# Fine expert weights one step later, and row sums between the second norm's statistics and its moments

## The diff under test

In the lists of VectorE and of the DMA queue the fine weights of expert e move from step e + 2 to step e + 3; the coarse weights stay in step e + 2 on ScalarE. The moments of the second norm are cut out of the function that adds the residual, and are called after the row sums of the softmax, directly ahead of the root and the shift; these in turn move ahead of the first norm's moments of later blocks.

```diff
             for i in range(NB + 2):
-                e = i - SPLIT_FROM
+                e = i - SPLIT_FROM - 1
                 if 0 <= e < E:
                     sp.wait_ge(w_lo_set, e + 1)
                     sp.dma_start(split_w[e].bitcast(fp32), w_split[e % 2][:].rearrange("p s k -> p (s k)").bitcast(fp32)).then_inc(w_stored[e % 2], 16)
...
                 if b == GROUPS[r][-1]:
                     settle(last)
-                    if r >= 2:
-                        dve.wait_ge(xn2_set, GROUPS[r - 2][-1] + 1)
-                    settle(moments(stats2, n, mean2[r % 2][:, 0:n], var_eps2[r % 2][:, 0:n]))
+
+            def second_moments(r):
+                n = len(GROUPS[r]) * TI
+                if r >= 2:
+                    dve.wait_ge(xn2_set, GROUPS[r - 2][-1] + 1)
+                settle(moments(stats2, n, mean2[r % 2][:, 0:n], var_eps2[r % 2][:, 0:n]))
...
                     settle(DVE.reduce_sum(row_sum[:], probs[:], axis=X))
                     DVE.reciprocal(row_scale[:], row_sum[:]).then_inc(scale_set, 1)
+                if 0 <= i - 2 < NB and i - 2 == GROUPS[GROUP_OF[i - 2]][-1]:
+                    second_moments(GROUP_OF[i - 2])
+                    second_shift(GROUP_OF[i - 2])
                 for k, step in NORM_STEP.items():
                     if step == i:
                         for c in FIRST_NORMS[k]:
                             first_moments(c)
-                if 0 <= i - 2 < NB and i - 2 == GROUPS[GROUP_OF[i - 2]][-1]:
-                    second_shift(GROUP_OF[i - 2])
                 for r in ROUTE_OF[i]:
                     route_on(r)
...
-                e = i - SPLIT_FROM
+                e = i - SPLIT_FROM - 1
                 if 0 <= e < E:
                     dve.wait_ge(w_hi_set, e + 1)
                     DVE.tensor_tensor(w_split[e % 2][:, 1, :], w_raw[e % 2][:], w_split[e % 2][:, 0, :].bitcast(fp32),
```

## The computation

```python
# attention: one 64 x 64 adjacency for all graphs
n = layernorm(x)
e = leaky_relu((n @ W1) @ (n @ W2).T, 0.2)      # per graph
a = softmax(where(adj > 0, e, -1e12))
x = x + relu(a @ (n @ W3))

# experts: 8 of them, hidden size 341, the best 2 per token
n = layernorm(x)
p = softmax(n @ router_w.T)
gates = top2(p) / (sum(top2(p)) + 1e-9)
y = einsum(silu(n @ w1[e].T) * (n @ w3[e].T), w2[e])
x = x + sum over e of gates[e] * y[e]
```

## Baseline

| what | value |
|---|---|
| time, median of 3 runs | 663.21 us (661.94 to 664.76) |
| time of the profiled execution | 663.8 us |
| span of its trace | 662.0 us |
| TensorE busy | 460.1 us (70%) |
| VectorE busy | 416.7 us (63%) |
| ScalarE busy | 314.4 us (47%) |
| GpSimd busy | 390.5 us (59%) |
| GpSimd scatter of the first phase | 128 transfers, 126.0 us busy |
| GpSimd adds to the output | 156 transfers, 248.9 us busy |

### Profiler output for the unedited kernel

How to read it: one execution, slowest core, us unless ns; L and a number is a source line. 1 busy time by engine, 2 the same in 40 slices (tenths; PEclk the granted TensorE clock), 3 DMA queues, 4 the chain that set the end, 5 groups by cost and what they waited for, 6 DMA issues and landing times.

```text
span 662.0 us, 8200 instructions
## 1 busy us (share of the span) xinstructions
PE 460.1 (70%) x2123; PEld 349.7 (53%) x2123; DVE 416.7 (63%) x1243; ACT 314.4 (47%) x653; POOL 390.5 (59%) x315
## 2 busy tenths in 40 slices
PE   4566657575768642103988899999989998997930
PEld 3455546363556531102666576766666676775720
DVE  4857755857778768710766576767767666773730
ACT  3455457465765723001544455555545554553520
POOL 4310540172765747771077787878778787687855
PEclk9766667666777755555999999999999999998975
DMA  8503536342221212236367787968879797787623
GB/s 213 153 18 108 194 102 190 112 173 103 81 72 58 69 41 64 101 135 244 121 171 194 197 200 196 214 177 203 197 210 207 192 202 193 185 185 204 107 25 27
DMA packets 59598, 96.62 MB, mean 146 GB/s; under 512 B 7072, under 2 KB 44320, under 8 KB 53536
## 3 DMA queue, kind: packets, MB, share of 16 engines
q1 hardware_dynamic: 32992, 77.34, 35.4%
q0 software_dynamic: 26560, 18.76, 19.5%
HBM read 61.75 MB, written 34.33 MB: 145 GB/s over the span
## 4 chain that ended last, share of the span: by engine, by line
POOL 31%; issue 18%; DMA 14%; DVE 14%; PE 11%; ACT 11%; SPq 1%; POOLq 0%; ACTq 0%; DVEq 0%
POOL out_dram L829 23%; DMA out_dram<-y_row,xt 12%; POOL sorted_rows L804 7%; ACT xn L416 3%; ACT rows L403 3%; PE ps L270 2%; DVE stats L535 2%; PE ps L271 1%; PE ps L272 1%; PE ps L311 1%; ACT w L472 1%; DVE low L650 1%; ACT att L458 1%; ACT rows L409 1%; PE ps L314 1%
## 5 line engine op out<-in xcount | busy, mean ns | idle before, releaser
L829 POOL DMA_INDIRECT out_dram<-y_row,xt x156 | 248.9, 1595 | 108.2 <-issue 45.2
L804 POOL DMA_INDIRECT sorted_rows<-rows,where x128 | 126.0, 985 | 134.5 <-DVEq L629 97.6
L496 ACT ACTIVATE act<-ps 128x512 f32<-128x512 f32 (+1 forms) x117 | 69.8, 596 | 156.3 <-PE ps L272 156.3
L742 DVE TENSOR_TENSOR hid<-ps,act 128x512 f32<-128x512 f32 (+1 forms) x117 | 80.7, 690 | 99.9 <-PE ps L272 99.6
L270 PE MATMUL ps<-x_hi,w 128*128 128x512 f32 (+1 forms) x234 | 99.7, 426 | 1.8 <-DMA w<-split_w 1.8
L272 PE MATMUL ps<-x_hi,w 128*128 128x512 f32 (+1 forms) x234 | 93.1, 398 | 0.0
L271 PE MATMUL ps<-x_lo,w 128*128 128x512 f32 (+1 forms) x234 | 92.8, 396 | 0.0
L724 DVE TENSOR_TENSOR hid_lo<-hid,hid_hi 128x512 fp32r<-128x512 f32 (+1 forms) x117 | 80.3, 687 | 9.3 <-ACT hid_hi L483 9.3
L483 ACT ACTIVATE hid_hi<-hid 128x512 fp32r<-128x512 f32 (+1 forms) x117 | 72.7, 623 | 0.0
L270 PE MATMUL ps<-hid_hi,w 128*128 128x512 f32 (+1 forms) x117 | 49.6, 424 | 21.4 <-ACT y_sb L488 21.4
L346 PE MATMUL ps<-ident,xt 128*128 128x128 f32 x156 | 24.8, 283 | 45.2 <-DMA xt<-sorted_rows 45.2
(11 more groups left out here) (142 smaller groups left out, 795.3 us busy)
## 6 DMA issues: line engine op xcount, KB each, us to landing
w<-split_w SPq DMA_DIRECT2D x39, 1066.0 KB, 6.0
xt<-sorted_rows SPq DMA_DIRECT2D x39, 260.0 KB, 2.9
split_w<-w SPq DMA_DIRECT2D x8, 1066.0 KB, 5.0
w_raw<-weights_dram SPq DMA_DIRECT2D x8, 533.0 KB, 6.1
x_in<-x_dram SPq DMA_DIRECT2D x16, 256.0 KB, 5.4
out_dram<-x_in SPq DMA_DIRECT2D x16, 256.0 KB, 4.4
out_dram<-y_row,xt POOLq DMA_INDIRECT x156, 4.7
sorted_rows<-fill SPq DMA_DIRECT2D x9, 260.0 KB, 2.8
```

Source lines behind the costliest of these rows:

```text
L496: SCA.activation(act[j % 2][0:m, :], h1_ps[j % 2][0:m, :], ACT.Silu).then_inc(act_set, 1)
L742: DVE.tensor_tensor(hid[j % 3][0:m, :], h3_ps[j % 2][0:m, :], act[j % 2][0:m, :], ALU.mult).then_inc(hid_set, 1)
L804: POOL.indirect_dma_start(out=sorted_rows, out_offset=bass.IndirectOffsetOnAxis(ap=where[k][r % SR][:, c:c + 1], axis=0), in_=rows[k][:, b ...
L829: POOL.indirect_dma_start(out=out, out_offset=bass.IndirectOffsetOnAxis(ap=xt[i % XR][:, g, C:C + 1].bitcast(i32), axis=0), in_=y_row[i % ...
```

## A guess before measuring

The prediction took a first-phase loop between VectorE and ScalarE as the bound: 18 us saved in four pairs of steps, less 2 us for later moments, gives 16 us less, 647 us, range 640 to 656.

## On the chip

New time over old: 0.9632, so faster.

The kernel after the change takes 639.08 us (median; 637.96 to 639.92) against 663.48 us before: a ratio of 0.9632 with a 95% interval of 0.9606 to 0.9658, 24.4 us less. In the traces the whole difference lies in the first phase. The queue issues the first load of sorted rows for the expert phase at 303.85 us before and at 279.33 us after, 24.5 us earlier; from there to the end of the span it is 358.2 us before and 358.9 us after.

A forecast was written before the change was run, and what follows sets the result against it.

The forecast's parts named there:

- a loop between VectorE and ScalarE through VectorE's wait for the coarse weights: First phase: VectorE waits 37.0 us in 8 waits for coarse weights, delaying scores ScalarE needs; the change removes this wait.
- What two steps with weights would take: a plain pair of 24.90 us plus the 1.27 us of the subtraction, 26.2 us: First phase: each weight-splitting pair falls 5.2 us to about 26.2; subtraction stays on the path only in the routing step.
- Four pairs, 21 us, cut to 18 us because the earliest are less regular: First phase: four weight-carrying pairs of steps save 21 us, counted as 18 us for less regular early pairs.
- The moments behind the row sums give back 2 us: VectorE at the row sums: moments no longer fill its wait, shift comes about 1 us later; ScalarE loses 2 us overall.
- The store and the next raw load might come too late, with one step less: Store (5.0 us), raw load (6.1 us) behind late subtraction: ScalarE waits in six steps, about 668 us; slower: 0.04.

## Looking back

### Why the prediction was wrong

The prediction had the mechanism of the gain right, a loop between VectorE and ScalarE through VectorE's wait for the coarse weights, and mis-sized terms of its sum: 16 us less were forecast, 24.4 us measured, outside its range of 640 to 656 us. Steps are numbered by blocks of 512 tokens here, each from its first normalisation of x on ScalarE to the next one's.

The main cause of the measured gain is the wait of VectorE for the coarse weights. Before the change VectorE waited 37.0 us in eight steps for a copy that ScalarE makes at the end of its step, and the scores of the next step, which don't use weights at all, stood behind that wait in its list; ScalarE then waited for the scores. With only the fine weights a step later the kernel took 638.18 us, 25.4 us less than before. With the wait put back into that kernel, at the same place and for nothing, it took 654.07 us: the wait alone is worth 15.9 us of it by these times, and 17.6 us by the start of the expert phase's loads in the traces (278.38 us without it, 295.99 us with it). The rest, 8 to 10 us, is of the size of the subtraction's 1.27 us in each of eight steps (8 x 1.27 = 10.2), which had stood between the coarse weights and the scores; no run shows this share by itself. The Trainium skill says that VectorE's and ScalarE's queues are strictly first in, first out ("PSUM — Partial Sum Buffer", section "Engine vs sequencer instructions"); the trace with the wait put back agrees: the scores' first operation waits 24.3 us for weights that it doesn't read.

Point by point:

- *What two steps with weights would take: a plain pair of 24.90 us plus the 1.27 us of the subtraction, 26.2 us.* This term failed: the subtraction was left whole on the path. With the later fine weights alone steps 7 to 10 take 49.86 us, 24.9 a pair, and steps 3 to 10 25.3 a pair, so four pairs gained 24.4 us and not 21. With the subtraction all but left out of the changed kernel, steps 7 to 10 become only 0.4 us shorter, though VectorE has 4.3 us less to do: ScalarE's wait for the scores falls from 6.0 to 3.9 us, and its wait for TensorE's transposes rises from 4.3 to 6.4 us. VectorE was full in the routing step, as the prediction said, but a path through TensorE was nearly as long. Over steps 3 to 10 leaving it out saves 1.9 us (step 5 alone is 2.5 us shorter), where the sum had 5.1 us; the whole kernel without it took 636.23 us, 2.9 us less, and the intervals of the two overlap.
- *Four pairs, 21 us, cut to 18 us because the earliest are less regular.* This cut was without ground. With the later weights alone steps 3 to 6 fell from 62.42 to 51.32 us, 11.1 us, more than the 10.4 us of two regular pairs; steps 7 to 10 fell by 13.3 us. Together 24.4 us stand against the 18 us.
- *The moments behind the row sums give back 2 us.* Right, and a little small. With the moments put back ahead of the row sums the changed kernel takes 635.98 us, 3.1 us less, and VectorE's idle time ahead of the row sums falls from 11.3 to 4.3 us.
- *The root and shift ahead of the first norm's moments.* The sum left this out. In step 2, which comes ahead of all weights, the shift stood behind 16 statistics of later blocks (3.16 us) and their moments, and ScalarE waited 3.73 us for it; after the change it doesn't wait there. The step fell from 16.55 to 12.67 us, and over the whole kernel the move is worth 2.2 us: 638.18 with the later weights alone, 635.98 with this move besides. Before, then after (start, us, instruction, idle before it):

```profile
33.26 3.16 DVE L535 BATCH_NORM_STATS2 stats<-x_in 128x6 f32<-128x128 f32 x16
...
40.25 0.16 DVE L570 SCALAR_TENSOR_TENSOR shift<-mean,rstd 128x4 f32<-128x4 f32 x1
...
40.45 1.65 ACT L403 ACTIVATE rows<-x_in,shift,rstd 128x128 f32<-128x128 f32 x4 [3.73 <-DVE shift L570]
```

```profile
35.90 0.16 DVE L573 SCALAR_TENSOR_TENSOR shift<-mean,rstd 128x4 f32<-128x4 f32 x1
...
36.35 1.65 ACT L403 ACTIVATE rows<-x_in,shift,rstd 128x128 f32<-128x128 f32 x4
```

- *The store and the next raw load might come too late, with one step less.* They did not: no coarse copy waits. The loads land 6.2 us after their issue (median), and the copy that follows its load most closely starts 10.65 us after that issue (54.35 to 65.00 us).

By kernel the parts are 25.4 us from the later weights and 2.2 us from the earlier shift, less 3.1 us for the later moments. These are differences along one chain of kernels from before to after, so their sum, 24.5 us, has to meet the measured 24.4 and is no test of them. By place, in the trace of the changed kernel, steps 3 to 10 became 22.05 us shorter, where the sum had 16, and step 2 became 3.9 us shorter, where it had nothing; what comes ahead gained 0.5 us, and what lies between step 10 and the expert phase lost 1.9 us.

The price of the subtraction itself was sound: the Trainium skill's formula for adding two float32 tensors, (N + 151) / 0.96 ns ("VectorE: DVE Perf Modes", section "The TRN2 errata — SBUF-src ops pay a fixed extra latency per instruction"), gives an estimate of 1.27 us for 1066 elements, and the trace agrees with 1.27 us. What failed was the place that the sum gave it, not its length.

One share stays open. The same 190 matmuls of steps 7 to 10 kept TensorE busy for 41.00 us before, at a mean granted clock of 0.70 of full speed, and for 36.77 us with the later weights alone, at 0.76; with the wait put back it was 41.27 us at 0.68. ScalarE waits for TensorE in these steps, so a part of what the wait cost may be the lower clock; no run separates it.

### What to carry to other kernels

Where an in-order engine waits for a side job, look at what stands behind that wait in its list: if the next turn of the main loop does, the loop pays for the wait, and moving the consumer one turn later can take it away, as here, if the buffer that comes free later is still free in time. Put independent work ahead of a wait, and small operations that others need soon ahead of long ones that nobody awaits; here the moments were taken out of a waiting time, and that cost 3.1 us. When the new length of a step is taken from plain steps of the same trace, a full engine is no reason to add a moved operation's whole time: look also at how soon the next wait behind it, for another engine, would set the pace instead. Here 1.27 us was added to a pair, and leaving the operation out shortened a pair by 0.2 us.

### What the runs showed of the hardware

Over steps 7 to 10 the mean granted clock of TensorE rose from 0.70 of full speed to 0.77 after the change, and the busy time of the same 190 matmuls fell from 41.00 to 36.69 us, while its idle time fell from 22.2 to 14.3 us. Shorter idle time did not by itself go with a higher clock: with the later fine weights and the wait put back TensorE idled 17.9 us in these steps, and the mean was 0.68. Before, and with the wait put back (stretch and its length, busy time of PE, PEld, DVE, ACT and POOL with instructions, granted clock, DMA share, GB/s):

```profile
106.74:169.94 63.20, 41.00 (x190) 31.49 (x189) 43.76 (x153) 37.67 (x87) 22.01 (x23) 0.70 0.39 131
```

```profile
102.54:161.73 59.19, 41.27 (x190) 32.74 (x190) 43.85 (x153) 37.57 (x87) 23.20 (x24) 0.68 0.42 143
```

Four float32 transposes of 128x128 took 1.12 us at the lower level of the granted clock (0.50 of full speed, 1.2 GHz) and 0.66 us at the higher one (1.00, 2.4 GHz), in step 10 and in step 9 after the change; TensorE had been idle directly ahead of them for 0.92 and 0.99 us:

```profile
119.93 0.66 PE L307 MATMUL ps<-ident,xn 128*128 128x128 f32 x4 [0.99 <-ACT xn L416]
...
132.38 1.12 PE L307 MATMUL ps<-ident,xn 128*128 128x128 f32 x4 [0.92 <-ACT xn L416]
```
